# Graph attention: the order of scatter, scores and turning in TensorE's step

### What does this kernel compute?

```python
h = (x @ W).reshape(n, NHEAD, OUT_FEATS)
h_l = (a_l * h).sum(-1)
h_r = (a_r * h).sum(-1)
e = h_l[row] + h_r[col]
e = jnp.where(e > 0, e, ALPHA * e)
m = jax.ops.segment_max(e, row, num_segments=n)
ex = jnp.exp(e - m[row])
denom = jax.ops.segment_sum(ex, row, num_segments=n)
att = ex / (denom[row] + 1e-16)
msg = att[:, :, None] * h[col]
out = jax.ops.segment_sum(msg, row, num_segments=n)
...
x = x + _L0_gnn_ref(h, L0_gnn_W, L0_gnn_a_l, L0_gnn_a_r, src, dst)
```

### What does the change do?

In TensorE's step, the scatter of unit v-5 is moved from behind the scores and the turning to the front of the step. Its waits go with it. Nothing else differs.

```diff
             def attention(v, r, on):
+                if on(5):
+                    o = (r + 3) % RING
+                    pe.wait_ge(ohw_ready, v - 4)
+                    scatter(0, v - 5, o, lambda g: ohw[:, o % 2, g, :], lambda g: msg[:, o, g, :], AW, msgs, v - 4)
                 if on(2):
                     o = (r + 2) % RING
                     pe.wait_ge(ohT_ready, v - 1)
...
                 if on(1):
                     turn_one_hot(0, 0, v - 1, (r + 7) % OHS)
-                if on(5):
-                    o = (r + 3) % RING
-                    pe.wait_ge(ohw_ready, v - 4)
-                    scatter(0, v - 5, o, lambda g: ohw[:, o % 2, g, :], lambda g: msg[:, o, g, :], AW, msgs, v - 4)
```

### What did one profiled run look like?

How to read it: one execution, slowest core, us unless ns; L and a number is a source line. 1 busy time by engine, 2 the same in 40 slices (tenths; PEclk the granted TensorE clock), 3 DMA queues, 4 the chain that set the end, 5 groups by cost and what they waited for, 6 DMA issues and landing times.

```text
span 5552.2 us, 100946 instructions
## 1 busy us (share of the span) xinstructions
PE 4083.8 (74%) x20544; PEld 2844.1 (51%) x20545; DVE 3798.6 (68%) x12562; ACT 2442.2 (44%) x7085; POOL 3552.1 (64%) x3691
## 2 busy tenths in 40 slices
PE   4776666888766666777777777777787777877777
PEld 2335555655545454444444446555565555655555
DVE  8998876777765555333566656777766777667776
ACT  1139887784432222000111112555565555655555
POOL 3777767777457775777567771577725777257772
PEclk6786666778878888666699998999999999999999
DMA  6037756666946664333245541466625666256662
GB/s 217 22 90 214 208 180 184 154 158 169 145 133 184 183 184 125 104 105 105 84 116 131 131 131 45 128 183 181 182 76 146 183 182 180 74 152 182 182 181 72
DMA packets 625440, 802.76 MB, mean 145 GB/s; under 512 B 306447, under 2 KB 461320, under 8 KB 625285
## 3 DMA queue, kind: packets, MB, share of 16 engines
q0 software_dynamic: 166784, 419.68, 26.7%
q1 hardware_dynamic: 393708, 294.33, 18.3%
q10 hardware_dynamic: 64792, 87.10, 5.6%
HBM read 637.90 MB, written 161.27 MB: 144 GB/s over the span
## 4 chain that ended last, share of the span: by engine, by line
DVE 24%; issue 20%; POOL 18%; PE 15%; DMA 10%; ACT 6%; DVEq 5%; ACTq 0%; SPq 0%; POOLq 0%
POOL gat L736 18%; DMA gat<-rows,DIDX 6%; DVE msg L1687 6%; PE ps L1762 6%; DVE small L1679 6%; PE ps L1816 5%; DVEq L396 4%; ACT small L975 3%; PE ps L1752 2%; DMA gat<-rows_h,SIDX 2%; DVE wide L1375 1%; PE ps L1860 1%; DVE KEEP L1256 1%; DVE KEEP L1257 1%; DVE KEEP L1259 1%
## 5 line engine op out<-in xcount | busy, mean ns | idle before, releaser
L736 POOL DMA_INDIRECT gat<-rows,DIDX x2640 | 2526.7, 957 | 1444.4 <-issue 712.1
L1286 DVE TENSOR_TENSOR ACC<-ps,ACC 125x256 f32 (+2 forms) x1540 | 635.5, 413 | 847.1 <-PE ps L1816 597.0
L1816 PE MATMUL ps<-msg,ohw 128*125 128x258 f32 (+1 forms) x3520 | 1005.2, 410 | 9.4 <-ACT ohw L965 9.1
L1816 PE MATMUL ps<-gat,oh 128*125 128x256 f32 x1760 | 719.6, 550 | 362.1 <-DMA gat<-rows,DIDX 259.7
L1816 PEld LDWEIGHTS ps<-gat,oh 128*125 128x125 f32 x1760 | 420.6, 265 | 585.0 <-issue 314.2
L1816 PEld LDWEIGHTS ps<-msg,ohw 128*125 128x125 f32 x3520 | 637.9, 201 | 92.3 <-ACT ohw L965 12.8
L1958 PE MATMUL ps<-BT,DH 125*128 x1320 | 367.1, 278 | 404.7 <-DVE msg L1687 279.8
L888 ACT ACTIVATE msg<-oh,gat 128x125 f32<-128x125 f32 x1760 | 522.1, 385 | 223.0 <-DMA gat<-rows_h,SIDX 174.3
L965 ACT ACTIVATE ohw<-DH,small 128x125 f32<-128x125 bf16 x1320 | 454.6, 392 | 336.0 <-DVE small L1674 332.7
L971 ACT ACTIVATE msg<-msg 128x512 f32<-128x512 f32 x660 | 415.7, 630 | 376.8 <-DVE msg L1687 376.8
L1836 PE MATMUL ps<-IDENT,msg 128*125 128x128 f32 x1760 | 394.4, 394 | 199.9 <-ACT msg L888 118.5
(11 more groups left out here) (299 smaller groups left out, 6755.7 us busy)
## 6 DMA issues: line engine op xcount, KB each, us to landing
DH<-turned_of SPq DMA_DIRECT2D x660, 192.0 KB, 2.7
spill<-gat SPq DMA_DIRECT2D x220, 260.0 KB, 3.0
gat<-spill ACTq DMA_DIRECT2D x220, 260.0 KB
gat<-rows,DIDX POOLq DMA_INDIRECT x2640
turned_of<-msg SPq DMA_DIRECT2D x220, 192.0 KB, 2.1
by_dst<-msg SPq DMA_DIRECT2D x20, 792.0 KB, 16.8
ohT<-by_dst SPq DMA_DIRECT2D x220, 64.0 KB, 2.2
BT<-in_edge_attr SPq DMA_DIRECT2D x50, 250.0 KB
```

What stands on the lines that cost most here:

```text
L736: pool.indirect_dma_start(gat[:, r, g, 0:width], None, table, bass.IndirectOffsetOnAxis(ap=index[:, v * G + g:v * G + g + 1], axis=0)).the ...
L1286: dve.tensor_tensor(A[:, bass.ds(t * aw, width)], psum[6 + r % 2][0:P, 0:width], A[:, bass.ds(t * aw, width)], ALU.add).then_inc(acc_done, 1)
L1816: ins = pe.matmul(psum[6 + r % 2][0:P, 0:width], lhs(g), rhs(g), start=(g == 0), stop=(g == G - 1))
```

### What were the times without the change?

| what | value |
|---|---|
| time of the profiled execution | 5553.95 us |
| its span | 5552.2 us |
| busy: TensorE, VectorE, ScalarE, GpSimd | 74%, 68%, 44%, 64% |
| attention pass, first to last score matmul (L1860) | 959.7 to 1493.0 us |
| 1350 to 1400 us, busy of 50 us: PE, DVE, ACT, POOL | 40.41, 37.08, 20.17, 35.73 us |
| granted TensorE clock there, and between 1100 and 1150 us | 0.90, 0.73 |
| 1000 to 1500 us: L922 (ScalarE, degrees) | x18, mean 2366 ns |
| 1000 to 1500 us: L1410 and L1407 (VectorE, degrees) | x54 and x18, means 676 and 673 ns |
| 1000 to 1500 us: L1860 waiting for VectorE's L1462 (scores) | 47.6 us, 41 times |

### What did the forecast say?

The prediction took the attention pass, with TensorE nearly always at work, to bound the stretch and become a serial loop through ScalarE. Terms +96, +40 and +10, together about +140 us, gave 5700 us, 8 in 10 between 5645 and 5755.

### What happened to the run time?

Run time went up by 3.1%.

The changed kernel takes 5735.98 us in the median (5733.26 to 5737.78, four runs), the kernel before 5563.14 us beside it: ratio 1.0311, 95% interval 1.0296 to 1.0326, or 173 us more. The profiled span is 5733.5 us against 5552.2.

The account below looks back on a forecast made before the run.

Parts of the forecast that it names:

- the attention pass sets the end in full: Attention pass, 533.3 us for 220 units: whatever it gains or loses should reach the kernel's end in full.
- the moved scatter closes a serial loop through ScalarE: Attention pass: turning, copy, exponent, ohw, scatter, scores, turning become one serial loop per unit, 2.86 us a step.
- ScalarE's part of the loop: Attention step: copy to end of ohw 0.76 us when ScalarE need not wait, plus some 0.05 us of hand-over.
- TensorE's part of the loop at the full clock: Attention step: from the scatter's first weight load to ScalarE's copy, 2.05 us.
- the term of +96 us: Attention pass: 220 serial steps of 2.86 us make 629 us against 533, so +96 us.
- The clock: Attention pass: low-clock scatter 2.04 us instead of about 1.1, adding some 0.2 us in about a quarter of steps, +40.
- The +10 us for the degree work: First 128 steps of the pass: degree work on ScalarE and VectorE falls partly into the loop, some +10 us.
- The three terms: Attention pass: serial loop +96, low clock +40 and degree work some +10, together about +140 us.
- The way to a faster kernel that the forecast named: Attention pass: less waiting for scores, earlier partial sums; about 5515 us if ScalarE's chain were hidden; chance of faster 0.04.

### Why was the prediction right in its outcome, and which of its terms were wrong?

The main cause. TensorE's turning came to stand right ahead of the scatter that needs `ohw`, while ScalarE makes `ohw` only after it has copied the turned one-hots. That closed a loop of one unit: scatter, scores, turning, copy, `ohw`, scatter. With `ohw` moved ahead of the copy, the changed kernel took 5512.63 us and not 5735.98. The loop cost so much because TensorE, which then did less work in each microsecond, was granted a lower clock. With six matmuls per step whose result nobody reads put into that wait, the loop still took 2.31 us, the granted clock in the pass went from 0.61 to 0.96, and the kernel took 5577.83 us.

Point by point:

- That the attention pass sets the end in full was right. It went from 533.3 to 712.2 us (+178.9), what follows it stayed at 4058 us, and the kernel lost 173 us. GpSimd, whose record scatter had ended at about the same time as the pass, now did nothing from 1500 to 1700 us and started its next work only when the pass was over.
- That the moved scatter closes a serial loop through ScalarE was right. The timeline shows each link following on the one before it, and TensorE's matmuls waited 181.5 us for `ohw`, before not at all. The Trainium skill has the order that makes it so: in "TensorE: Matmul & The Clock Gate", section "Architectural detail: the array is 16× 32×32, not 1× 128×128", ScalarE works strictly first in, first out. The trace agrees: `ohw` of a unit whose one-hot had long been there started only behind the copy, 0.38 us after the copy's start.
- ScalarE's part of the loop, from the start of its copy to the next scatter, was forecast as 0.76 us and 0.05 us of hand-over, and is 0.84 us.
- TensorE's part of the loop at the full clock, from the scatter's first weight load to ScalarE's copy, was mis-sized: 2.05 us forecast, 1.48 measured. The 2.05 us were a start-to-start distance in the old order, with 0.49 us in it in which the scores' weight loads were not being issued. In the new order the first of these loads starts 0.77 us after the scatter's first (1152.05 to 1152.82), before it was 1.22. So the loop is 2.32 us and not 2.86, and the term of +96 us for 220 such loops is too large: with six extra matmuls in the wait and the clock at 0.96 the pass took 1516.3 - 959.8 = 556.5 us, 23 us more than before. These 23 us are what answers to the term, and not the price of the loop at an equal clock, as the pass before ran at 0.79. Against the changed kernel with `ohw` ahead of the copy, which has no such loop and took 492.3 us at 0.91, it is 64 us.
- The clock was mis-sized the other way, and more. The forecast gave it +40 us: some 0.2 us each in about a quarter of the steps. As worded that is 55 steps and 11 us; 0.2 us comes near 40 only if it is added in all 220. In the trace every step from 1350 to 1650 us ran at the low clock, and a step there is 3.42 us, 1.10 us more than at the full clock. The pass took 712.2 us at a mean clock of 0.61 and 556.5 us at 0.96 with more work in it: some 156 us belong to the lower clock. This is the step of the prediction that failed. It left out that in the new order TensorE does less per microsecond and is granted a lower clock for it.
- That 5735.98 us lies within the forecast range of 5645 to 5755 is in part luck: the loop's term was some 73 us too large (96 against 23), the clock's some 116 us too small (40 against 156), and the two errors cancelled for the most part.
- The +10 us for the degree work falling into the loop was not measured by itself. The three terms add up to 146 us, which the forecast rounded to 140.
- The way to a faster kernel that the forecast named, TensorE waiting less for VectorE's scores and partial sums reaching VectorE earlier, was there but blocked by the loop. With `ohw` ahead of the copy the early scatter made the kernel 0.75% faster than the kernel before (5512.63 against 5554.15 us), and the score matmuls' waits for VectorE in the pass went from 52.5 to 1.3 us. The reordering of ScalarE alone gave 5557.89 us, ratio 1.0005. How much of that gain is the shorter pipeline and how much the clock, which rose from 0.79 to 0.91 in the pass, no run separates.

### What carries over to other kernels?

When a step of a pipeline is turned round, write down for each wait which unit the other engine has just done and what stands before it in that engine's own order: the change made the scatter one unit earlier against scores and turning, and the copy ahead of `ohw` became part of the loop. Where a change makes TensorE wait in every step, price its work at the low clock as well: here, of 179 us, 156 went away when the clock rose and 23 stayed. To tell the two apart, put matmuls whose result is dropped into the wait; here the kernel got faster by doing more, with the granted clock up from 0.61 to 0.96, which is the sign that the clock was the cost.

### What did the runs show of the hardware?

- The busy share of TensorE in the records says little of the clock that it is granted. In the changed kernel TensorE was busy 220.70 of 300 us at a clock of 0.50. With `ohw` ahead of the copy, in a stretch that also has the degree work in it, it was busy about 36 of every 50 us between 1000 and 1200 us at 0.97 to 1.00; this kernel finished some 22 units in 50 us (332 to 345 matmuls between 1050 and 1200 us, 12 a unit and 20 more every sixth unit), the changed one 14 in its slow stretch (168, 12 a unit). The four matmuls of a scatter took 1.14 us at the full clock and 2.10 at the low one, so a throttled engine looks as busy as a fast one.
- At the low clock the loop is 3.42 us, so TensorE does a third less work per microsecond than in the 2.32 us loop, and the level of 0.50 held for 300 us without a break. It looks as if the low state kept itself up in this way; no run tested that alone. The Trainium skill says in "TensorE: Matmul & The Clock Gate", section "What's actually happening", that the throttled state is the default and that activity releases it. The rows agree: six extra matmuls per step in the wait brought the clock of the pass from 0.61 to 0.96.
- The length of the regular wait does not decide the clock by itself. With the wait at 0.87 us in each case, six matmuls elsewhere in the step gave 1.00 between 1000 and 1300 us, where the changed kernel without them had 0.68 to 0.74.
- The effect of dropped work isn't proportional: three extra matmuls per step in the wait won 18 us by the absolute times and 8 us against the kernel before beside each, where the intervals of the two ratios overlap; six won 158 or 149 us.
